# Graph network layer: row table in 8 KB pieces with two gathers per node tile, short last chunks, one-hot products for 30 half chunks

### Which function is being tuned?

```python
def _genconv(h, edge_attr, src, dst, w1, b1, g1, bb1, w2, b2, t):
    msg = relu(h[src] + edge_attr) + EPS_MSG
    m = msg * t
    seg_max = segment_max(m, dst, num_segments=N)
    ex = exp(m - seg_max[dst])
    denom = segment_sum(ex, dst, num_segments=N)
    alpha = ex / (denom[dst] + 1e-16)
    agg = segment_sum(msg * alpha, dst, num_segments=N)
    out = h + agg
    z = relu(_layernorm(out @ w1 + b1, g1, bb1))
    return z @ w2 + b2
...
h = x @ enc_node_w + enc_node_b
e = edge_attr @ enc_edge_w + enc_edge_b
h = _genconv(h, e, src, dst, ...)                       # layer 0
for i in range(1, L):                                   # layers 1 to 3
    z = relu(_layernorm(h, ln_g[i], ln_b[i]))
    h = h + _genconv(z, e, src, dst, ...)
return relu(_layernorm(h, ln_g[0], ln_b[0]))            # then x + this, and a last layer norm
```

### Which lines change?

The row table becomes pieces of 64 floats, written so that each partition of a chunk's row buffer is one run of up to 8 KB, with one DMA per chunk; each node tile then takes two gathers of 256 bytes a row in place of one of 512. The last chunks of a layer become 512, 512, 256, 128 and 128 columns wide (54 chunks in place of 51). The chunks with one-hot products are those of 4 to 47 whose number isn't a multiple of three: 30 in place of 23. In layer 0 the lane masks and the counting of keys move from VectorE to ScalarE. The one-hot loads are issued by SyncE instead of ScalarE. `find_positions` computes the two row numbers of the new layout.

```diff
-NCH = -(-COLS // CH)
+NBLK = -(-COLS // CH)
+TAIL = [512, 512, 256, 128, 128]
+WIDTHS = [CH] * ((COLS - sum(TAIL)) // CH) + TAIL
+STARTS = [sum(WIDTHS[:_c]) for _c in range(len(WIDTHS))]
+NCH = len(WIDTHS)
+SLIM = NCH - len(TAIL)
...
-CHOSEN = [c for c in range(NCH) if c % 2 == 0 and 4 <= c <= 48]
+CHOSEN = [c for c in range(4, 48) if c % 3 != 0]
...
-    rows_by_chunk = rows_table[0:BOUNDARY_ROW, :].rearrange("(c b i h) (f e) -> c (h f) i b e", c=NCH, i=SQ, h=HALVES, f=FB)
+    rows_by_block = rows_table[0:BOUNDARY_ROW, :].rearrange("(c p b) e -> c p (b e)", c=NBLK, p=P)
...
+            def store_rows(layer, c):
+                g = layer * NCH + c
+                blk, at = block_of(c)
+                n = (CH - at if layer == 0 and c == NCH - 1 else width(c)) // SQ
+                sp.wait_ge(rows_ready, g + 1)
+                sp.dma_start(rows_by_block[blk, :, at * 2:at * 2 + n * 2 * SQ],
+                             rows[g % 2][:, 0:n].rearrange("i b q j -> i (b q j)")).then_inc(stored[g % 2], 16)
+
+            def load_part(layer, n, part):
+                a, b = PARTS[part]
+                sp.wait_ge(used, (banks_before(layer, n) - 1) * PIECES_1H + b)
+                if layer <= 2:
+                    sp.wait_ge(hot_stored[part], 16 * (EARLY if layer == 1 else NB1H))
+                sp.dma_start(one_hot[:, a:b].bitcast(f32), one_hot_dram[n * P:(n + 1) * P, a:b].bitcast(f32)).then_inc(hot_landed[part], 16)
...
-                    sp.wait_ge(rows_ready, g + 1)
-                    n = NSQ if layer == 0 else width(c) // SQ
-                    for a in range(NSTORE if c < NCH - 1 else NSTORE // 2):
-                        sp.dma_start(rows_by_chunk[c, a, :, 0:n, :],
-                                     rows[g % 2][a * SQ:(a + 1) * SQ, 0:n].rearrange("i b q j -> i b (q j)")).then_inc(stored[g % 2], 16)
...
+                    if layer > 0:
+                        if c == 0:
+                            sp.wait_ge(x_ready, g + 1)
+                        for part in reversed(range(len(PARTS))):
+                            n = -1 if c == 0 else one_hot_bank(layer, c + 2 - part)
+                            if n is not None and n + 1 < NB1H and not built_in(layer, n + 1):
+                                load_part(layer, n + 1, part)
+                    store_rows(layer, c)
...
                     for t in range(t0, t0 + n):
-                        pool.indirect_dma_start(out=agg[:, t, :], out_offset=None, in_=rows_table,
-                                                in_offset=bass.IndirectOffsetOnAxis(ap=pos_i[:, t:t + 1], axis=0))\
-                            .then_inc(agg_gathered[i], 16)
+                        for f in range(FB):
+                            pool.indirect_dma_start(out=agg[:, t, f * 2 * SQ:(f + 1) * 2 * SQ], out_offset=None, in_=rows_table,
+                                                    in_offset=bass.IndirectOffsetOnAxis(ap=pos_i[:, f, t:t + 1], axis=0))\
+                                .then_inc(agg_gathered[i], 16)
...
+            def spread_lanes(n, ks):
...
+                    nc.scalar.activation(lane_miss, lane_bytes[n % 2], ACT.Abs, bias=lane_off[:, :]).then_inc(off_lane, 1)
...
+                for k in ks:
+                    nc.scalar.activation(lane_bits[n % 2][:, k * BW:(k + 1) * BW].bitcast(u8), lane_miss, ACT.Relu,
+                                         bias=bit_value[:, k:k + 1], scale=-float(4 << k)).then_inc(spread, 1)
+
+            def count_keys(i):
...
+                nc.scalar.activation(junk[:, :], key_rows[i % KEY_SLOTS], ACT.Sign, scale=-1.0, bias=query_under[:, i:i + 1],
+                                     accum_out=cnt_eq[:, i:i + 1]).then_inc(counted_under, 1)
...
                     messages(layer, c)
+                    n = one_hot_bank(layer, c + 3)
+                    building = n is not None and built_in(layer, n)
+                    if building:
+                        spread_lanes(n, range(0, 2))
                     exponents(layer, c)
+                    if building:
+                        spread_lanes(n, range(2, GB))
                     if c < NCH - 1:
                         penalties(layer, c + 1)
-                    if layer > 0:
-                        for part in range(len(PARTS)):
-                            n = -1 if c == 0 else one_hot_bank(layer, c + 2 - part)
-                            if n is not None and n + 1 < NB1H and not built_in(layer, n + 1):
-                                load_part(layer, n + 1, part)
+                    if layer == 0 and c in PREP_CHUNKS:
+                        count_keys(c - PREP_CHUNKS[0])
...
             def softmax_sums(layer, c):
-                if c == NCH - 1:
+                if c >= SLIM:
                     numerator_sums(layer, c - 1)
...
-            def build_masks(n):
-                dve.wait_ge(bits_landed[n % 2], 16 * (n // 2 + 1))
-                d = Steps(build_steps, 2 * n)
-                d.link(v.tensor_scalar(lane_mask.bitcast(u8), lane_bytes[n % 2], node_f[:, 0:1], 255.0, ALU.is_equal, ALU.mult))
-                d.link(v.tensor_tensor(lane_bits.rearrange("p (k c) -> p k c", k=GB),
-                                       lane_mask.bitcast(i32).unsqueeze(1).broadcast_to([P, GB, BW]),
-                                       bit_words[:, :].unsqueeze(2).broadcast_to([P, GB, BW]), ALU.bitwise_and))
```

More of the change, by code:

```diff
@@ L21 @@
 FB = F // SQ
-NSTORE = P // SQ
 EA = -(-EDGES // HALVES)
@@ L29 @@
 SKIP = (COLS - EA) // P
-BOUNDARY_ROW = NCH * CH * HALVES
-ZERO_ROW = BOUNDARY_ROW + 1
-TABLE_ROWS = BOUNDARY_ROW + 2
+BLOCK_ROWS = P * NSQ
+FB_STEP = SQ * NSQ
+BOUNDARY_ROW = NBLK * BLOCK_ROWS
+ZERO_ROW = BOUNDARY_ROW + FB
+TABLE_ROWS = ZERO_ROW + FB
 EPS_MSG = 1e-7
@@ L60, in width @@
 def width(c):
-    return min(CH, COLS - c * CH)
+    return WIDTHS[c]
 def tiles(c):
@@ L94, in part_of, with block_of @@
     return 0 if i < SPLIT else 1
+def block_of(c):
+    return STARTS[c] // CH, STARTS[c] % CH
 def keep_chunks(b):
@@ L104 @@
     GATHERS_UP_TO.append((GATHERS_UP_TO[_g - SLOTS] if _g >= SLOTS else 0) + HALVES * (gathered_tiles(_g // NCH, _c) - first_tile(_c)))
-assert NCH % SLOTS == 0 and NT % GB == 0 and SUB * P == NB1H * BANK_COLS
+assert sum(WIDTHS) == COLS and NCH % SLOTS == 0 and NCH % 2 == 0 and NT % GB == 0 and SUB * P == NB1H * BANK_COLS
 assert all(tiles(c) == KT and c >= 3 for c in CHOSEN)
@@ L158, in gnn_kernel @@
         scale_of = sb("scale_of", [P, NT])
-        bit_words = sb("bit_words", [P, GB], i32)
-        idx = sb("idx", [P, NCH * KT * HALVES], i32)
+        bit_value = sb("bit_value", [P, GB])
+        lane_off = sb("lane_off", [P, 1])
+        idx = sb("idx", [P, NBLK * KT * HALVES], i32)
         attr = slots("attr", SLOTS, [P, CH])
@@ L198, in gnn_kernel @@
         lane_bytes = [b[:, PIECES_1H * BW:(PIECES_1H + 1) * BW].bitcast(u8) for b in bits_now]
-        lane_bits = shared[:, (PIECES_1H + 1) * BW:(PIECES_1H + 1 + GB) * BW].bitcast(i32)
-        lane_mask = shared[:, (PIECES_1H + 1 + GB) * BW:(PIECES_1H + 2 + GB) * BW]
+        lane_bits = [b.bitcast(i32) for b in (shared[:, (PIECES_1H + 1) * BW:(PIECES_1H + 1 + GB) * BW], sb("lane_bits_odd", [P, GB * BW])[:, :])]
+        lane_miss = shared[:, (PIECES_1H + 1 + GB) * BW:(PIECES_1H + 2 + GB) * BW].bitcast(u8)
         node_in = slots("node_in", 2, [P, TG, F])
@@ L224, in gnn_kernel @@
         junk = sb("junk", [P, RC], u8)
+        query_under, query_over = sb("query_under", [P, NT]), sb("query_over", [P, NT])
         sign = sb("sign", [P, 1])
@@ L242, in gnn_kernel @@
         to_end = sb("to_end", [P, NT])
-        pos_i = sb("pos_i", [P, NT], i32)
+        pos_i = sb("pos_i", [P, FB, NT], i32)
+        pos_n = sb("pos_n", [P, NT], i32)
+        digit_i = sb("digit_i", [P, 3, NT], i32)
+        digit_f = sb("digit_f", [P, 3, NT])
         X = [ctx.enter_context(nc.psum_tensor(f"X{s}", [P, CH], f32)) for s in range(XS)]
@@ L383, in _ @@
                     g = layer * NCH + c
[L384 to L387, removed]
+                    if c % KEEP_CHUNKS == 0 and c < NCH - KEEP_CHUNKS and layer * NKEEP + c // KEEP_CHUNKS >= 1:
+                        load_keep(layer * NKEEP + c // KEEP_CHUNKS + KEEP_SLOTS - 1)
                     while loaded <= min(g + SLOTS + 2, (layer + 1) * NCH + SLOTS - 1, LAYERS * NCH - 1):
@@ L401, in _ @@
                             load_bits(n + 2)
-                    sp.wait_ge(rows_ready, g + 1)
-                    n = NSQ if layer == 0 else width(c) // SQ
-                    for a in range(NSTORE if c < NCH - 1 else NSTORE // 2):
-                        sp.dma_start(rows_by_chunk[c, a, :, 0:n, :],
-                                     rows[g % 2][a * SQ:(a + 1) * SQ, 0:n].rearrange("i b q j -> i b (q j)")).then_inc(stored[g % 2], 16)
-                    if c == NCH - 1:
-                        sp.wait_ge(ends_ready, layer + 1)
-                        sp.dma_start(rows_table[BOUNDARY_ROW:BOUNDARY_ROW + 1, :],
```

(87 more changed lines are left out.)

47 lines of the change are left out of this document (17 added, 30 removed).

### What did one profiled run look like?

The page is one execution under the profiler, slowest core; times in us unless marked ns, Lnnn a source line. Parts: engine busy times, 40 slices in busy tenths (PEclk is TensorE's granted clock), DMA queues, the critical chain, the costliest instruction groups (busy, mean ns, idle before and its releaser), DMA issues.

```text
span 4418.4 us, 44196 instructions
## 1 busy us (share of the span) xinstructions
PE 2881.8 (65%) x16632; PEld 1376.5 (31%) x16632; DVE 2910.7 (66%) x2828; ACT 1533.2 (35%) x1870; POOL 2529.7 (57%) x2621
## 2 busy tenths in 40 slices
PE   3567666776437777777444777777733677777763
PEld 2223233332313333333231333333322233333323
DVE  6587889898526666666644666666655466666675
ACT  2133333334223333333322333333333233333343
POOL 6565566665365666656346566666535566666642
PEclk7777778888558888888656888888856788878875
DMA  6577778787337777777524777777743577777762
GB/s 158 148 197 203 197 210 222 193 226 193 68 89 194 200 206 205 203 199 206 140 76 103 198 205 206 207 204 202 197 89 86 144 205 206 207 204 209 207 153 44
DMA packets 1038196, 774.19 MB, mean 175 GB/s; under 512 B 912794, under 2 KB 931743, under 8 KB 1014368
## 3 DMA queue, kind: packets, MB, share of 16 engines
q1 hardware_dynamic: 928048, 445.38, 41.5%
q10 hardware_dynamic: 25120, 227.42, 13.9%
q0 software_dynamic: 84816, 98.59, 9.4%
HBM read 478.68 MB, written 292.44 MB: 175 GB/s over the span
## 4 chain that ended last, share of the span: by engine, by line
PE 30%; issue 21%; DVE 17%; another core or an unknown queue 13%; ACT 11%; POOL 4%; DMA 3%; ACTq 0%; SPq 0%; POOLq 0%; DVEq 0%
PE X L522 24%; DVE decay L831 5%; POOL gath L464 4%; PE X L505 3%; DVE X L836 2%; ACT X L633 2%; ACT msg L631 2%; DVE state_all L846 2%; DMA one_hot<-one_hot_dram 2%; ACT decay L643 2%; PE X L532 2%; ACT X L648 2%; ACT decay L621 1%; ACT X L644 1%
## 5 line engine op out<-in xcount | busy, mean ns | idle before, releaser
L464 POOL DMA_INDIRECT gath<-z_table,idx x2488 | 2410.1, 969 | 1524.9 <-issue 754.7
L522 PE MATMUL X<-one_hot,z_parts 128*64 128x512 fp8e5 x13800 | 2142.6, 432 | 994.1 <-issue 887.9
L522 PEld LDWEIGHTS X<-one_hot,z_parts 128*64 128x64 bf16 x13800 | 939.4, 122 | 2196.3 <-issue 1628.7
L829 DVE TENSOR_TENSOR decay<-decay,top 128x1 f32<-128x1 f32 x204 | 32.1, 157 | 1268.2 <-ACT X L633 1210.9
L631 ACT ACTIVATE msg<-X,edge_bias 128x1024 f32<-128x1024 f32 (+1 forms) x204 | 225.5, 1105 | 1661.1 <-remote 1061.1
L643 ACT ACTIVATE decay<-X 128x1024 f32<-128x1024 f32 (+1 forms) x204 | 207.3, 1016 | 970.1 <-DVE X L836 730.4
L817 DVE STREAM_TRANSPOSE rows_all<-state_all 128x1024 f32<-128x1024 f32 (+1 forms) x408 | 501.5, 1229 | 7.0
L846 DVE TENSOR_TENSOR_SCAN state_all<-decay,state_all,X 128x1024 f32<-128x1024 f32 (+1 forms) x204 | 466.3, 2286 | 24.5 <-ACT X L648 20.6
L831 DVE TENSOR_TENSOR_SCAN decay<-X,decay 128x1023 f32<-128x1023 f32 (+1 forms) x204 | 474.6, 2326 | 7.3
L862 DVE TENSOR_TENSOR_SCAN state_all<-decay,state_all,X 128x1024 f32<-128x1024 f32 (+1 forms) x204 | 465.9, 2284 | 0.0
L505 PE MATMUL X<-attr,enc_edge 128*128 128x512 f32 x808 | 424.7, 645 | 23.5 <-issue 11.8
(11 more groups left out here) (150 smaller groups left out, 1076.2 us busy)
## 6 DMA issues: line engine op xcount, KB each, us to landing
rows_table<-rows_all SPq DMA_DIRECT2D x802, 256.0 KB
one_hot<-one_hot_dram ACTq DMA_DIRECT2D x69, 1920.0 KB
attr<-attr_t SPq DMA_DIRECT2D x200, 512.0 KB
one_hot<-one_hot_dram ACTq DMA_DIRECT2D x69, 1280.0 KB
one_hot_dram<-one_hot SPq DMA_DIRECT2D x23, 1920.0 KB
gath<-z_table,idx POOLq DMA_INDIRECT x2488
one_hot_dram<-one_hot SPq DMA_DIRECT2D x23, 1280.0 KB
keep<-keep_dram SPq DMA_DIRECT2D x200, 128.0 KB
```

The lines of the kernel that those rows point to most:

```text
L464: pool.indirect_dma_start(out=gath[s][:, n * F:(n + 1) * F], out_offset=None, in_=z_table, in_offset=bass.IndirectOffsetOnAxis(ap=idx[:, c ...
L522: last = nc.tensor.matmul(x[h * F:(h + 1) * F, BANK:CH], z_parts[:, i * GB + k, third, :], one_hot[:, i, k, h * BANK:(h + 1) * BANK], star ...
```

### How long did it take before?

| what | value |
|---|---|
| time, median of 3 runs (lowest, highest) | 4429.18 us (4417.38, 4449.15) |
| the profiled execution: time, span | 4420.34 us, 4418.4 us |
| TensorE matmuls busy | 2881.8 us (65%), 16632 instructions |
| VectorE busy | 2910.7 us (66%), 2828 instructions |
| ScalarE busy | 1533.2 us (35%), 1870 instructions |
| GpSimd busy | 2529.7 us (57%), 2621 instructions |
| DMA | 1038196 packets, 774.19 MB; 912794 packets under 512 B |
| VectorE busy in tenths, 40 slices | 6587889898526666666644666666655466666675 |
| granted TensorE clock in tenths, 40 slices | 7777778888558888888656888856888788878875 |

### What did the forecast say?

TensorE was taken to bound the product chunks. About -170 us there, -50 in layer 0, +45 in the node phase and -25 for tail and last store gave 4429 - 200 = 4230 us, range 3990 to 4490.

### What happened to the run time?

Run time went up by 8.2%.

The changed kernel takes 4785.59 us (median of 10 runs, 4771.24 to 4800.84) beside 4421.23 us for the kernel before (10 runs too): a ratio of 1.0817, 95% interval 1.0793 to 1.0841. It is slower by 8%, and the time lies above the forecast range.

A forecast was written before the change was run, and what follows sets the result against it.

The forecast's parts named there:

- What bounds the stage: Product chunks of layers 1 to 3: TensorE sets the 37.9 us that one pair of chunks takes.
- Why TensorE is slow to issue: Product chunks, layers 1 to 3: small store packets crowd DMA; 8 KB pieces free about 15% of DMA time, most slowness goes.
- The sum for three chunks: Layers 1 to 3: three chunks go from 57 to 53 us, 4 us saved 15 times, about -170 us.
- The way to slower: Slow issue belongs to each product: three chunks take 68 us, kernel about 4850 us; slower by over 1% given 0.23.
- ScalarE's queue: Layers 1 to 3: ScalarE stands still 12.35 us before a message; its queue holds the one-hot loads, which move to SyncE.
- The node phase: Layer ends: 25 more gathers a layer become the limit, about +12 us a layer, +45 us in all.
- The short tail and the faster last store: Layer ends: short last chunks and a faster last store give about -25 us.
- Layer 0: VectorE, near 90% busy, loses masks and key counts and gains seven builds: about -50 us.

### Why was the prediction wrong?

The main cause of the loss is that seven more half chunks a layer went from GpSimd, which had slack (it already waited 68.0 us for TensorE in layer 1's product stage), to TensorE, which sets the pace. With the old 23 products put back into the changed kernel the ratio to the kernel before fell from 1.082 to 1.020 (each ratio on its own chip). Between the two traces chunks 4 to 46 of layers 1 to 3 took 203 of the 357 added us. The second cause is the doubled node gathers: alone on the kernel before they cost 134 us, a ratio of 1.031.

- **What bounds the stage: right.** The prediction said that TensorE sets the pace of the product chunks. With 100 matmuls a product chunk in place of 150, and all loads kept, the changed kernel took 4316.55 in place of 4784.31 us.
- **Why TensorE is slow to issue: wrong, and the step that failed.** The prediction put the stretch with one matmul every 1.4 us down to DMA engines crowded by 256 B store packets, and had most of it go. With 8 KB stores and the old products the DMA share of the stage fell from 0.74 to 0.57, and TensorE's weight loads still waited 334.5 us for issue in layer 1 (333.2 before). The slow issue goes with GpSimd's bursts of gathers: with half of the edge gathers left out it nearly vanished (173 starts of TensorE instructions about 0.70 us apart, 909 in the changed kernel on the same chip), while DMA was busier; with a pause after every fifth gather there were 307. The count in the prediction was loose as well: it had 16 products of one chunk come 1.4 us apart, but in the trace the first six of them run at the usual pace and ten take the 12.6 us of the slow stretch. So the change freed DMA time for which almost nothing in this stage waited (2.2 us of TensorE's waits for one-hot loads in layer 1 before).
- **The sum for three chunks: mis-sized for that reason.** 53 us were expected, 60 measured: +203 us in three layers in place of -170. The 57 us taken for the kernel before came from one pair of chunks; its mean was 55.5. The terms themselves (42 us of products, 10 of edge products and row additions) come close to the 48 us that three chunks take with half of the edge gathers left out. What was left out is the burst of 16 gathers in every three chunks: the 12 us between 48 and 60 went with the long bursts (that fewer gathers gave part of it in another way isn't ruled out).
- **The way to slower: near in time, with another mechanism.** It had the slow issue come with each product, 68 us for three chunks and 4850 us. It comes with each long burst; measured were 60 us and 4786 us, so that the nearness of 4850 us is luck.
- **ScalarE's queue: wrong.** The prediction saw ScalarE stand still for 12 us before a message and named the one-hot loads in its queue. With the loads on SyncE and the old 23 products the stops were as before: 263.0 us in 21 waits in layer 1's stage, 265.1 in 22 before. What ScalarE waits for is a signal of TensorE. In the kernel before a row addition ends at 1611.74 us, but the trace has the update of its semaphore (the counter on which ScalarE waits) at 1625.90, and the message starts at 1626.25. Only with the new choice of product chunks does the profile name TensorE's row additions outright: 356.5 us, 44.3 before.
- **The node phase: wrong size.** 25 more gathers a layer, 1.25 us each, were priced at 12 us, so that 19 of their 31 us counted as hidden without a row that shows it. The node groups that could hide them run after the last gather: 66.0 us from it to the next layer's first scan in layer 1, 69.9 after. The gathers stand ahead of these in line; first to last they took 30.0 us and now 61.3, +31 us a layer as issued, +125 us in all in place of +45.
- **The short tail and the faster last store: half right.** The last scan to the first node gather shrank from 14.2 to 7.6 us in layer 1, but there the stretch from the scan of chunk 46 to the last scan, with eight chunks in place of five, took 7.9 us more: -4 us in four layers, not -25.
- **Layer 0: wrong.** -50 us were expected since VectorE loses masks and counts. Chunks 0 to 46 took 996.3 us, 993.2 before. With two thirds of the product matmuls this stretch fell from 1006.2 to 889.9 us on one chip: with 30 products TensorE sets the pace there too. The relief of VectorE is worth something where the products stay at 23: on one chip 1010.1 us, and 1029.3 in the kernel before with two gathers per node tile.

The isolated parts add up to more than the whole (6 points for the products, 3 for the gathers, 8 measured), so the rest of the change gives something back. On one chip the changed kernel with the old 23 products took 4659.14 us, and the kernel before with only the two gathers per node tile 4702.16: the new stores, the short tail, the work moved to ScalarE and the loads on SyncE are together worth 43 us, about one point. The products' share comes from two chips.

### What carries over to other kernels?

Before moving work from one engine to another, price it by the engine that sets the pace: 8 gathers spared on an engine with slack buy nothing when they add 150 matmuls to the one without. A freed resource (DMA share 0.74 to 0.57) is worth only what waited for it, and a slow stretch that coincides with one busy unit may belong to another that is busy at the same time; line its start and end up with each unit over the whole trace before putting a cause into the sum. Count what stands in line after the last of a serial run of gathers before taking any of it as cover for more of them.

### What did the runs show of the hardware?

TensorE's issue falls to one instruction every 0.70 us while GpSimd issues indirect gathers back to back. With two starts 0.62 to 0.78 us apart called slow, the first slow start in bursts of 11 gathers or more mostly comes some 8 us or more after the burst begins (median 10.0 us before, 9.9 after) and the last one about 2.9 us after its last gather ends; weight loads and matmuls slow down alike. It is not set by the DMA share (0.57 with it, 0.68 nearly without). TensorE's semaphore updates come late in the same stretches: in the kernel before, 72 of the 199 row additions whose update the trace shows were reported over 10 us after their last matmul's end; in the changed kernel 57 of 205 were over 1 us late, and 2 of 206 with half of the edge gathers. By which path GpSimd's gathers hold up TensorE stays open, and so does whether the length of a burst counts or the number of gathers under way at once.

In the slow stretch the granted clock falls to half (1.2 GHz in place of 2.4): around one burst of 16 gathers in layer 1 of the changed kernel (1590 to 1610 us) it is full from 1567 to 1601 us, while TensorE is first busy and then slow from 1598 on, and half from 1601 to 1618 us, 6 us beyond the end of the slow stretch. So the next products were slow as well: 58 in 10.00 us, where 80 took 9.16 us at the full clock. The mean clock of the stage was 0.88 with long bursts and 0.95 with half the gathers.

After five gathers of 128 rows, 1.25 us apart, GpSimd waited another 3.5 us on average until they had landed.
